# Two attention openings reordered: queries and scores by halves of the rows, layer 1's first rows turned ahead of the weight fold

**Profiler page.** How to read it: one execution, slowest core, us unless ns; L and a number is a source line. 1 busy time by engine, 2 the same in 40 slices (tenths; PEclk the granted TensorE clock), 3 DMA queues, 4 the chain that set the end, 5 groups by cost and what they waited for, 6 DMA issues and landing times. The chain is left out here.

```text
span 1372.7 us, 25408 instructions
## 1 busy us (share of the span) xinstructions
PE 1311.3 (96%) x9798; PEld 1232.0 (90%) x9798; DVE 780.5 (57%) x1736; ACT 737.5 (54%) x1405; POOL 480.3 (35%) x378
## 2 busy tenths in 40 slices
PE   6999999999989999999999998999999889999996
PEld 5987969969659999999999998899999779999996
DVE  6567687785874535535435334576777865457322
ACT  4455565554555556655555554455553645656644
POOL 0101001000026646556566543110201256767533
PEclk9999999999999999999999999999999999999998
DMA  6102041230235536445353334031212275564322
GB/s 226 63 13 93 16 130 47 68 93 1 95 108 140 149 57 158 114 90 147 84 127 64 57 63 120 0 111 66 83 36 93 78 233 134 138 169 111 53 46 41
DMA packets 73675, 127.48 MB, mean 93 GB/s; under 512 B 7952, under 2 KB 53664, under 8 KB 73504
## 3 DMA queue, kind: packets, MB, share of 16 engines
q1 hardware_dynamic: 46816, 81.92, 18.1%
q0 software_dynamic: 26688, 43.34, 16.7%
HBM read 100.44 MB, written 24.79 MB: 91 GB/s over the span
## 5 line engine op out<-in xcount | busy, mean ns | idle before, releaser
L2555 DVE TENSOR_TENSOR m_hidden_lo<-m_act_out,m_hidden_hi 128x512 fp32r<-128x512 f32 x224 | 154.8, 692 | 349.2 <-ACT m_hidden_hi L2495 338.3
L434 PE MATMUL banks<-m_down_hi,m_hidden_hi 128*128 128x256 f32 x896 | 256.2, 286 | 0.4 <-DVE lists L1674 0.4
L434 PE MATMUL banks<-m_down_lo,m_hidden_hi 128*128 128x256 f32 x896 | 253.7, 283 | 0.0
L434 PE MATMUL banks<-m_down_hi,m_hidden_lo 128*128 128x256 f32 x896 | 253.7, 283 | 0.0
L434 PE MATMUL banks<-m_xt_hi,m_up_hi 128*128 128x256 f32 x640 | 184.1, 288 | 1.4 <-DVE m_xt_lo L2538 1.4
L434 PE MATMUL banks<-m_xt_hi,m_up_lo 128*128 128x256 f32 x640 | 180.7, 282 | 0.0
L434 PE MATMUL banks<-m_xt_lo,m_up_hi 128*128 128x256 f32 x640 | 180.6, 282 | 0.0
L434 PEld LDWEIGHTS banks<-m_down_hi,m_hidden_hi 128*128 128x128 f32 x896 | 169.9, 190 | 3.1 <-DVE lists L1674 0.5
L434 PEld LDWEIGHTS banks<-m_down_lo,m_hidden_hi 128*128 128x128 f32 x896 | 169.8, 190 | 0.0
L434 PEld LDWEIGHTS banks<-m_down_hi,m_hidden_lo 128*128 128x128 f32 x896 | 169.7, 189 | 0.0
L2495 ACT ACTIVATE m_hidden_hi<-m_act_out 128x512 fp32r<-128x512 f32 x224 | 141.6, 632 | 7.1
(11 more groups left out here) (387 smaller groups left out, 3426.9 us busy)
## 6 DMA issues: line engine op xcount, KB each, us to landing
stage<-in_up SPq DMA_DIRECT2D x22, 512.0 KB, 5.4
stage<-in_down SPq DMA_DIRECT2D x21, 512.0 KB, 4.1
stage<-in_ctx_rows SPq DMA_DIRECT2D x20, 512.0 KB, 3.9
stage<-in_ctx_cols SPq DMA_DIRECT2D x24, 402.0 KB, 3.8
m_stage<-in_down SPq DMA_DIRECT2D x10, 512.0 KB, 5.4
m_stage<-in_up SPq DMA_DIRECT2D x9, 512.0 KB, 5.3
rows<-xn SPq DMA_DIRECT2D x8, 528.0 KB, 3.4
stage<-in_ctx_picked SPq DMA_DIRECT2D x8, 512.0 KB, 4.5
```

The costliest lines, as they stand in the source:

```text
L434: mm = q.e.matmul(dst, a, b, start=first and n == 0, stop=last and n == 2, skip_group_check=True)
L2555: q.e.tensor_tensor(lo, m.act[(n * HP + h) % ACTS], f32(hi), ALU.subtract).then_inc(*hidden_lo.mark((layer, n, h)))
```

**Old kernel.**

| | before |
|---|---|
| median time | 1387.7 us |
| profiled execution, time | 1375.1 us |
| profiled execution, span | 1372.7 us |
| TensorE busy | 1311.3 us (96%) |
| VectorE busy | 780.5 us (57%) |
| ScalarE busy | 737.5 us (54%) |
| GpSimd busy | 480.3 us (35%) |

**Reference program.**

```python
x = x + tanh(g_xattn[0]) * L0_xattn(layernorm(x), ctx)   # attention both ways, gated
x = x + tanh(g_ffn[0])   * L0_ffn(layernorm(x))          # 8 experts, top 4, hidden 1024
x = x + tanh(g_xattn[1]) * L1_xattn(layernorm(x), ctx)
x = x + tanh(g_ffn[1])   * L1_ffn(layernorm(x))          # 8 experts, top 2, hidden 1024

def L1_xattn(x, c):
    q = x @ Wq.T + bq
    k = c @ Wk.T + bk
    v = c @ Wv.T + bv
    attn = softmax(q @ k.T / sqrt(256))
    return (x + attn @ v) @ Wo.T + bo
```

**Modification.** Five parts:

- layer 1's first rows are measured by VectorE inside the last expert of layer 0, behind block 3, and normalized by ScalarE ahead of the last output rows (where the expert has more than four blocks);
- they are turned ahead of the fold, in banks 2 and 3, and the fold goes into banks 0 and 1, without the wait for the last output rows; the pull row of layer 1 goes ahead of the queries;
- the first batch's queries of both layers go half by half of the features: both halves of the result are accumulated together, starting when the first half of the turned rows is split;
- the first tile's scores of both layers go half by half too, and their maximum is taken in two reductions, the first of them after two banks;
- the first tile's probabilities are turned in the order 0, 1, 3, 2, the first two groups after the first exponential alone.

```diff
 def tensor_turn_x(q, name, layer, b):
...
-                bank, emptied = gen.take(use, los, use)
-                q.wait_ge(*emptied)
+                if (name, layer, b) == ("xl", 1, 0):
+                    bank = gen.lend(use, ps[:, 2 + k, :])
+                else:
+                    bank, emptied = gen.take(use, los, use)
+                    q.wait_ge(*emptied)
 def tensor_fold(q, layer):
...
             if layer:
-                q.wait_ge(*y_out.of(0, E * NB - 1))
...
+                mb, cb = gen.lend(("fold", 1), ps[:, 0, :]), gen.lend(("fold_cols", 1), ps[:, 1, :])
...
+        def tensor_first_queries(q, layer):
+
+            q.wait_ge(*los.of("fold", layer))
+            if layer:
+                q.wait_ge(*y_out.of(0, E * NB - 1))
+            x, banks = att[layer].xl[0], []
+            for m in range(KD):
+                name = ("g", layer, 0, m)
+                bank, emptied = gen.take(name, los, name)
+                q.wait_ge(*emptied)
+                banks.append(bank)
+            for k in range(KD):
+                q.wait_ge(*los.of("xl", layer, 0, k))
+                for m in range(KD):
+                    mm = three(q, banks[m], wt(layer, WQ, k, m * P), (x[0][:, k, :], x[1][:, k, :]), k == 0, k == KD - 1)
+                    if k == KD - 1:
+                        mm.then_inc(*projected.mark(("g", layer, 0, m)))
...
+        def tensor_first_scores(q, layer):
+
+            g, c_ = att[layer].g[0], ops[layer].ctx_c
+            if layer:
+                q.wait_ge(*added.of(0, "all"))
+            for k in range(KD):
+                q.wait_ge(*los.of("g", layer, 0, k))
+                for c in range(CHUNKS):
+                    q.wait_ge(*ready(("cc", layer, 0, k, c // 2)))
+                    mm = three(q, ps[:, c, 0:CW], (g[0][:, k, 0:P], g[1][:, k, 0:P]),
+                               (c_[0][:, k, c * CW:(c + 1) * CW], c_[1][:, k, c * CW:(c + 1) * CW]), k == 0, k == KD - 1)
+                    if k == KD - 1 and c == 1:
+                        mm.then_inc(*scored.mark((layer, 0, 0, "half")))
+            mm.then_inc(*scored.mark((layer, 0, 0)))
 def vector_scores(q, layer, b, i):
...
+            if b == 0 and i == 0:
+                q.wait_ge(*scored.of(layer, 0, 0, "half"))
+                q.wait_ge(*soft.last())
+                q.e.tensor_reduce(peak[:, 0:1], ps[:, 0:2, 0:CW], AX.XY, ALU.max).then_inc(*soft.mark())
+                q.wait_ge(*scored.of(layer, 0, 0))
+                q.e.tensor_reduce(top[:, 0, 0:1], ps[:, 2:CHUNKS, 0:CW], AX.XY, ALU.max).then_inc(*soft.mark())
+                q.wait_ge(*soft.last())
+                q.e.scalar_tensor_tensor(top[:, 0, 1:2], top[:, 0, 0:1], peak[:, 0:1], r, ALU.max, ALU.add).then_inc(*soft.mark())
...
+        def group_order(b, i):
+
+            return (3, 0, 1, 2) if b or i else (0, 1, 3, 2)
 def tensor_turn_probs(q, layer, b, i):
-            q.wait_ge(*exped.of(layer, b, i, 1))
-            for n in (3, 0, 1, 2):
+            for n in group_order(b, i):
+                q.wait_ge(*exped.of(layer, b, i, 0 if b == 0 and i == 0 and n < 2 else 1))
...
 def tensor_attention_1(q):
+            tensor_turn_x(q, "xl", 1, 0)
             tensor_fold(q, 1)
-            tensor_turn_x(q, "xl", 1, 0)
+            tensor_pull_row(q, 1)
             tensor_queries(q, 1, 0)
-            tensor_pull_row(q, 1)
...
 def scalar_attention_1(q):
-            scalar_apply(q, "in", 1, 0)
+            scalar_turn_x(q, "xl", 1, 0)
             scalar_fold(q, 1)
-            scalar_turn_x(q, "xl", 1, 0)
+            scalar_pull_row(q, 1)
             scalar_queries(q, 1, 0)
-            scalar_pull_row(q, 1)
...
+        def scalar_finish(q, layer, j):
+
+            if layer == 0 and j > 3:
+                scalar_apply(q, "in", 1, 0)
             scalar_y(q, layer, E * NB - 1, exp[layer].w_last[(E - 1) % 2])
+            if layer == 0 and j <= 3:
+                scalar_apply(q, "in", 1, 0)
...
 def vector_block(q, layer, e, j):
...
+            if (layer, e, j) == (0, E - 1, 3):
+                measured_from.append(normed.count)
+                vector_measure(q, "in", 1, 0)
```

More of the change, by code:

```diff
@@ L736, in tensor_fold @@
             if layer:
-                q.wait_ge(*y_out.of(0, E * NB - 1))
[L738 to L741, removed]
+                mb, cb = gen.lend(("fold", 1), ps[:, 0, :]), gen.lend(("fold_cols", 1), ps[:, 1, :])
+            else:
+                mb, emptied = gen.take(("fold", layer), los, ("fold", layer))
+                q.wait_ge(*emptied)
+                cb, emptied = gen.take(("fold_cols", layer), los, ("fold_cols", layer))
+                q.wait_ge(*emptied)
             for m in range(KD):
@@ L859, in of_offset @@
             return offset[:, m:m + 1]
+        def tensor_first_queries(q, layer):
+            q.wait_ge(*los.of("fold", layer))
+            if layer:
+                q.wait_ge(*y_out.of(0, E * NB - 1))
+            x, banks = att[layer].xl[0], []
+            for m in range(KD):
+                name = ("g", layer, 0, m)
+                bank, emptied = gen.take(name, los, name)
+                q.wait_ge(*emptied)
+                banks.append(bank)
[5 more added lines that the diff above has]
+                        mm.then_inc(*projected.mark(("g", layer, 0, m)))
         def tensor_queries(q, layer, b):
+            if b == 0:
+                tensor_first_queries(q, layer)
+                return
             q.wait_ge(*los.of("xl", layer, b, KD - 1))
@@ L890, in vector_bias @@
                                          rcol[:, b % 2, i:i + 1]).then_inc(*soft.mark(("bias", layer, b)))
+        def tensor_first_scores(q, layer):
+            g, c_ = att[layer].g[0], ops[layer].ctx_c
+            if layer:
+                q.wait_ge(*added.of(0, "all"))
[8 more added lines that the diff above has]
+            mm.then_inc(*scored.mark((layer, 0, 0)))
         def tensor_scores(q, layer, b, i):
+            if b == 0 and i == 0:
+                tensor_first_scores(q, layer)
+                return
             g, c_ = att[layer].g[b % 2], ops[layer].ctx_c
@@ L921, in vector_scores @@
         def vector_scores(q, layer, b, i):
-            q.wait_ge(*scored.of(layer, b, i))
-            q.wait_ge(*soft.last())
-            q.e.tensor_reduce(top[:, i, 0:1], ps[:, 0:CHUNKS, 0:CW], AX.XY, ALU.max).then_inc(*soft.mark())
             r = rcol[:, b % 2, i:i + 1]
-            q.wait_ge(*soft.last())
-            q.e.tensor_tensor(top[:, i, 1:2], top[:, i, 0:1], r, ALU.add).then_inc(*soft.mark())
+            if b == 0 and i == 0:
+                q.wait_ge(*scored.of(layer, 0, 0, "half"))
[5 more added lines that the diff above has]
+                q.e.scalar_tensor_tensor(top[:, 0, 1:2], top[:, 0, 0:1], peak[:, 0:1], r, ALU.max, ALU.add).then_inc(*soft.mark())
+            else:
+                q.wait_ge(*scored.of(layer, b, i))
+                q.wait_ge(*soft.last())
+                q.e.tensor_reduce(top[:, i, 0:1], ps[:, 0:CHUNKS, 0:CW], AX.XY, ALU.max).then_inc(*soft.mark())
+                q.wait_ge(*soft.last())
+                q.e.tensor_tensor(top[:, i, 1:2], top[:, i, 0:1], r, ALU.add).then_inc(*soft.mark())
             q.wait_ge(*soft.last())
@@ L2157, in vector_attention_1 @@
         def vector_attention_1(q):
-            vector_measure(q, "in", 1, 0)
+            vector_turn_x(q, "xl", 1, 0)
             vector_fold(q, 1)
-            vector_turn_x(q, "xl", 1, 0)
             vector_queries(q, 1, 0)
@@ L2523, in scalar_experts @@
                     scalar_block(q, layer, e, 0)
-                blocks(q, layer, own, e, scalar_block)
+                blocks(q, layer, own, e, scalar_block, scalar_finish if e == E - 1 else None)
+            for _ in range(BT):
+                y_out.mark()
+            for _ in () if layer else range(TT):
+                applied.mark()
+        def scalar_finish(q, layer, j):
+            if layer == 0 and j > 3:
+                scalar_apply(q, "in", 1, 0)
             scalar_y(q, layer, E * NB - 1, exp[layer].w_last[(E - 1) % 2])
+            if layer == 0 and j <= 3:
+                scalar_apply(q, "in", 1, 0)
         def vector_turn_block(q, layer, e, j):
@@ L2579, in vector_block, with vector_finish @@
                     convert(q, "d", [quarter(layer, e + 1, KD + 1)])
+            if (layer, e, j) == (0, E - 1, 3):
+                measured_from.append(normed.count)
+                vector_measure(q, "in", 1, 0)
+        measured_from = []
+        def vector_finish(q, layer, j):
+            if layer == 0 and j <= 3:
+                normed.count = measured_from[-1]
+                vector_measure(q, "in", 1, 0)
         def vector_own(q):
@@ L2611, in vector_experts @@
                     vector_block(q, layer, e, 0)
-                blocks(q, layer, own, e, vector_block)
+                blocks(q, layer, own, e, vector_block, vector_finish if e == E - 1 else None)
         others_begun, adds_begun = [0, 0], [0]
@@ L2729, in gpsimd_finish @@
```

(4 more changed lines are left out.)

**Estimate beforehand.** TensorE was taken to bound the kernel, busy for 1311.3 of 1372.7 us, so only its waits at the two openings could pay. Layer 1 about 4.3 us plus layer 0 0.7 gave 5 us: 1383 us, 8 in 10 between 1375 and 1389.

**Outcome.** The kernel needs nearly the same time, 0.48% less.

The changed kernel takes 1378.16 us against 1384.85 us for the kernel before (medians of nine runs each): a ratio of 0.9952, 95% interval 0.9929 to 0.9975, or 6.7 us. The runs spread over 1372.02 to 1382.99 and 1379.29 to 1389.57 us.

What follows compares the result with a forecast made beforehand.

Steps and rivals of the forecast that it cites:

- the maximum's 0.9 us: Layer 1: half of the 1.83 us reduction moves under the last scores, 0.9 us off the wait for the probabilities.
- the clock's 1.2: Layer 1's queries ran at 0.66 of the clock; fewer holes ahead recover 1.7 us at full recovery, 1.2 counted.
- The waits ahead of layer 1's queries: Layer 1's opening: three TensorE waits, 3.3 us together, go; a new one of about 1.5 us comes; 1.8 us won.
- The halves in layer 1: Scores starting on the first half of the queries may give 0.4 us; the maximum taken by halves 0.9 us.
- The early turns of the probabilities: Layer 1: starting two turns after the first exponential buys little, as the second turn waits for the output weights' fold.
- Layer 0: Queries and scores start some 2 us earlier, but VectorE's conversions hold the first maximum; 0.7 us won.

Runs made afterwards that it cites:

- Two other kernels with the same layer 0 code: The halves alone against the kernel before, and the whole change with the first tile's maximum ahead of VectorE's measurement; first exponential 22.16 us behind the first product in both.

**Why the prediction was right in sum and wrong in steps.**

The forecast was 1383 us, about 5 us faster by the two openings of attention, with 1375 to 1389 us as its range. The kernel came to 1378.16 us, 6.7 us (3.5 to 9.8) under the kernel before. The time and its way were right; several terms were not.

That the sum came out is partly luck: some terms came out larger than forecast, two (the maximum's 0.9 us and the clock's 1.2) are not seen in the runs, and the 5 us were taken off 1387.7 us, the median of three runs, where nine runs gave 1384.85.

**Main cause.** TensorE stays the limit, and it waits less in the two openings, above all in layer 1's. In two profiled executions of each kernel, layer 1's opening, from the last expert's output rows to the second exponential, took 32.1 and 34.0 us before and 29.5 and 31.0 after, and TensorE was idle in it for 7.0 and 6.4 us before and for 4.8 us both times after. Layer 0's second exponential came at 46.2 and 46.7 us before and at 44.0 and 43.5 after. The means differ by 2.8 and 2.7 us, 5.5 of the 6.7 measured; the rest of the program took 1294 to 1303 us before and 1300 after, so no gain or loss is seen there beyond its own spread. Not all of the 5.5 is shorter waiting. TensorE's idle time makes up 1.9 us of it in layer 1 and 0.4 us in layer 0 (4.7 and 4.3 us before, 4.1 after, from the first product to the second exponential). The other 3 us or so are products that ran at TensorE's lower rate for less time. That differs between executions of one code too, and that the change brings it is not shown. In layer 1 the step that carries the gain is the early measurement and the turn of the rows ahead of the fold: with that part alone the first queries started 5.44 us behind the last output rows (7.83 before, 5.45 with the whole change). With the same time of half clock in it (two stretches of 3.4 us) layer 1's opening took 31.06 us with that part alone, 31.79 with queries, scores and maximum by halves alone and 30.95 with the whole change.

- **The waits ahead of layer 1's queries.** Predicted: three waits of 3.3 us go, a new one of about 1.5 us comes, 1.8 us won. Measured: 2.4 us. The new wait was 0.4 + 0.5 us around the pull row, so this term of the sum was sized too small.
- **The halves in layer 1.** Predicted on top of it: 0.4 us for the scores, 0.9 us for the maximum. The scores did follow sooner (1.41 us behind the last query product's start instead of 1.96), but the maximum gave nothing back: the exponential came 2.77 us behind the scores instead of 2.51. This step failed: the 0.9 us were counted as if VectorE stood idle by then. VectorE was still measuring the second batch when half of the scores lay ready, so the first half of the reduction began at 854.82 us, after the scores. With that measurement put behind the maximum the exponential followed by 1.73 us. The forecast had looked at VectorE's queue in layer 0 and not in layer 1. The Trainium skill's page "TensorE: Matmul & The Clock Gate" (Architectural detail) states that VectorE's queue is strictly first in, first out; this trace agrees.
- **Parts that overlap.** Alone, the halves started layer 1's queries 1.3 us sooner than before; behind the early turns they add nothing there (5.45 against 5.44 us). Both remove the wait for the turned rows, and it can be removed once. The timed gains agree with this, though their intervals don't prove it: 6.1 us (3.7 to 8.5) for the early rows alone, 2.9 (0.4 to 5.4) for the halves alone, 6.7 for the whole. With the early rows alone layer 1's opening was 1.0 and 3.0 us shorter than in the two executions of before; where the rest of the 6.1 us lies is not shown.
- **The clock.** Predicted: 1.2 us of the slow queries come back. This is not shown to have happened. The queries ran at full clock in one execution of the changed kernel and at half clock (0.50 granted, 1.2 GHz) in the other. Layer 1's opening held 3.4 and 10.2 us of half clock in the two executions of before, and 3.4 and 6.8 us after; in the first trace it only moved from the queries to the second tile's scores. Between the two executions of the changed kernel 3.4 us more of half clock cost 1.4 us.
- **The early turns of the probabilities.** Predicted to buy little, and right: the second turn stood 3.20 us behind the first exponential, and 3.19 with the old order, as it waits for the output weights' fold.
- **Layer 0.** Predicted 0.7 us, because VectorE's conversions held the first maximum. Measured 2.2 and 3.2 us in pairs of traces, by the second exponential. The conversions stand in the same queue behind the split of the queries, so they started 2.3 us sooner as the queries did. But not all of that is the order of work. In both executions of the changed kernel TensorE's rate first rose at about 14 us, in both of before at 24 to 26. Two other kernels with the same layer 0 code, in which the rate first rose at 22 to 23 us, reached the first exponential 22.2 us behind the first product; before, it was 23.8 and 24.6, and 20.6 with the early rise. So the order is worth at least 1.6 us there, more than the 0.7 forecast, and the early rise as much again. That the change causes the early rise is not shown: the kernel with the old order of turns had it too, and those two did not. By the second exponential TensorE's idle time was only 0.4 us less, also because the second wait in the turns of the probabilities grew from 0.5 to 1.1 us.

**What to carry to other kernels.**

Two cures for one wait don't add: ask of each part what it still removes once the other is in. A result that is split so that the next engine can start on its first half gains only if that engine is idle then, so look at what stands ahead in its queue. And where a change is worth half a per cent, compare stretches between the same two marks in more than one execution, and add up the time at low clock in each (single stretches of it lasted 3.4 or 6.8 us here), before reading anything from two spans. Where the start of the work moves from launch to launch, count from the first product.

**What the runs showed of the hardware.**

TensorE's clock in the openings fell in different places in executions of one code: in layer 0's second scores it was granted 0.72 over 36 to 42 us in one trace and 1.00 in another, and 27 products ran there instead of 36. In layer 1's second scores it fell behind waits that were short and broken up (1.9 and 1.1 us with turns between them), and stayed up in one execution in which the first of them was 0.8. But behind the same wait of 2.2 us the kernel before kept its full clock in one execution and ran at 0.50 in the other, so these waits alone don't decide it. The Trainium skill's page "TensorE: Matmul & The Clock Gate" (What's actually happening) states that one kernel can show different counts of slow products from run to run; the rows here agree. The same page of the Trainium skill also states that a hardware block sets the rate by how busy the engine has been.

The spread elsewhere was larger than the change: from layer 1's last exponential to the end, the same code took 310.9 to 319.0 us in eight profiled executions.
